# Expert stage of a post-LN transformer layer: the reciprocal root by Newton steps on VectorE, between normalisations of the other group

### Which function is being tuned?

```python
def _layernorm(h, g, b):
    mu = jnp.mean(h, axis=-1, keepdims=True)
    var = jnp.mean(jnp.square(h - mu), axis=-1, keepdims=True)
    return (h - mu) * jax.lax.rsqrt(var + LN_EPS) * g + b
...
topk_w, topk_idx = jax.lax.top_k(probs, TOP_K)
...
h = jnp.einsum('nc,ech->neh', x_flat, W1) + b1
h = _layernorm(h, g1, be1)
h = jax.nn.gelu(h, approximate=False)
expert_out = jnp.einsum('neh,eho->neo', h, W2) + b2
```

### What does the change do?

The reciprocal root of a group's variance is made on VectorE: the variance's bits are shifted right by one and subtracted from a constant, and three Newton steps of three operations follow, eleven operations on 128 x 4 values. GpSimd keeps only the scatters in its step. VectorE's step has another order: first the bias, statistics and variance of group g, then the four normalisations of g-1 with the first operations of g's root between them, then the rest of the root. The cast of the destinations and the sum of the gate move into that second half. VectorE's waits for `normed_ready`, its own signal, go.

```diff
             def expert_step(g):            # GpSimd
 
-                if g.within(GROUPS):
-                    pool.wait_ge(hidden_var_ready, g.number + 1)
-                    wait(pool, normed_ready, g.number - 1)
-                    pool.tensor_tensor(rstd[:, g.parity, :], var[:, g.parity, :], minus_half[:],
-                                       ALU.pow).then_inc(hidden_scale_ready, 1)
                 g = g.ahead(-2)
...
                 dve.wait_ge(hidden_ready, g.number + 1)      # VectorE, hidden_rows
-                wait(dve, normed_ready, g.number - 1)
...
                 for t in range(CHUNK):
                     then(dve.bn_aggr(mean_var[:, p, t, :], stats[:, p, t, :]))
                 sync(behind=CHUNK)
+                gate_rest(g)
+                sync()
+                dve.tensor_scalar(var[:, p, :], mean_var[:, p, :, 1], EPS, None, ALU.add).then_inc(hidden_var_ready, 1)
+
+            def destination(g):
+                p, q = g.parity, g.quarter
                 if not isinstance(g.number, int) or g.number >= 4:
                     dve.wait_ge(delivered[p], 16 * CHUNK * (g.pairs - 1))
                 then(dve.tensor_copy(dest[q][:], dest_f[:]))
-                then(dve.tensor_tensor(gate_part[:, 2, :], column_of(2), gate_part[:, 1, :], ALU.subtract))
-                sync(behind=2)
-                dve.tensor_scalar(var[:, p, :], mean_var[:, p, :, 1], EPS, None, ALU.add).then_inc(hidden_var_ready, 1)
+
+            def gate_rest(g):
+                then(dve.tensor_tensor(gate_part[:, 2, :], row_in[g.quarter][:, :, D + 2], gate_part[:, 1, :],
+                                       ALU.subtract))
+
+            def gate_sum_of(g):
+                dve.tensor_tensor(gate[g.quarter][:], gate_part[:, 0, :], gate_part[:, 2, :],
+                                  ALU.add).then_inc(gate_ready, 1)
+
+            def root_shift(g):
+                dve.wait_ge(hidden_var_ready, g.number + 1)
+                then(dve.tensor_scalar(root_bits[:], var[:, g.parity, :].bitcast(I32), 1, None,
+                                       ALU.logical_shift_right))
+
+            def root_guess(g):
                 sync()
-                dve.tensor_tensor(gate[q][:], gate_part[:, 0, :], gate_part[:, 2, :], ALU.add).then_inc(gate_ready, 1)
-
-            def norm_rows(g):
+                then(dve.tensor_scalar(root[:, 0, :].bitcast(I32), root_bits[:], -1.0, float(0x5f3759df),
+                                       ALU.mult, ALU.add))
+
+            def root_square(g, i, behind=0):
+                sync(behind)
+                then(dve.tensor_tensor(root_part[:, 0, :], root[:, i % 2, :], root[:, i % 2, :], ALU.mult))
+
+            def root_scale(g, i, behind=0):
+                sync(behind)
+                then(dve.scalar_tensor_tensor(out=root_part[:, 1, :], in0=root_part[:, 0, :], scalar=-0.5,
+                                              in1=var[:, g.parity, :], op0=ALU.mult, op1=ALU.mult))
+
+            def root_step(g, i, behind=0):
+                sync(behind)
+                out = root[:, 1 - i % 2, :] if i < 2 else rstd[:, g.parity, :]
+                a = dve.scalar_tensor_tensor(out=out, in0=root_part[:, 1, :], scalar=1.5, in1=root[:, i % 2, :],
+                                             op0=ALU.add, op1=ALU.mult)
+                if i < 2:
+                    then(a)
+                else:
+                    a.then_inc(hidden_scale_ready, 1)
+
+            def norm_row(g, t):
+                if not g.within(GROUPS):
+                    return
                 p = g.parity
-                dve.wait_ge(hidden_scale_ready, g.number + 1)
-                wait(dve, norm_turned, g.number - 1)
-                for t in range(CHUNK):
-                    a = dve.tensor_scalar(normed[p][:, t, :], hidden[p][:, t, :], mean_var[:, p, t, 0:1],
-                                          rstd[:, p, t:t + 1], ALU.subtract, ALU.mult)
-                a.then_inc(normed_ready, 1)
+                if t == 0:
+                    dve.wait_ge(hidden_scale_ready, g.number + 1)
+                    wait(dve, norm_turned, g.number - 1)
+                a = dve.tensor_scalar(normed[p][:, t, :], hidden[p][:, t, :], mean_var[:, p, t, 0:1],
+                                      rstd[:, p, t:t + 1], ALU.subtract, ALU.mult)
+                if t == CHUNK - 1:
+                    a.then_inc(normed_ready, 1)
 
             def expert_step(g):            # VectorE
-                if g.within(GROUPS):
-                    experts = load_experts(dve, registers, g.number)
-                if g.ahead(-1).within(GROUPS):
-                    norm_rows(g.ahead(-1))
-                if g.within(GROUPS):
-                    hidden_rows(g, experts)
+                last = g.ahead(-1)
+                if not g.within(GROUPS):
+                    for t in range(CHUNK):
+                        norm_row(last, t)
+                    return
+                hidden_rows(g, load_experts(dve, registers, g.number))
+                norm_row(last, 0)
+                root_shift(g)
+                norm_row(last, 1)
+                root_guess(g)
+                norm_row(last, 2)
+                root_square(g, 0)
+                norm_row(last, 3)
+                root_scale(g, 0)
+                destination(g)
+                root_step(g, 0, 1)
+                root_square(g, 1)
+                gate_sum_of(g)
+                root_scale(g, 1)
+                root_step(g, 1)
+                root_square(g, 2)
+                root_scale(g, 2)
+                root_step(g, 2)
```

More of the change, by code:

```diff
@@ L243, in post_ln_moe_layer @@
         gate_part = sb2("gate_part", [P, 3, CHUNK])
+        root_bits = sb2("root_bits", [P, CHUNK], I32)
+        root = sb2("root", [P, 2, CHUNK])
+        root_part = sb2("root_part", [P, 2, CHUNK])
         dest = [sb2(f"dest{i}", [P, CHUNK], U32) for i in range(4)]
@@ L1349, in expert_step @@
-            def expert_step(g):
-                if g.within(GROUPS):
-                    experts = load_experts(dve, registers, g.number)
-                if g.ahead(-1).within(GROUPS):
-                    norm_rows(g.ahead(-1))
-                if g.within(GROUPS):
-                    hidden_rows(g, experts)
-            per_step = 3 * CHUNK + 6
+            def gate_rest(g):
+                then(dve.tensor_tensor(gate_part[:, 2, :], row_in[g.quarter][:, :, D + 2], gate_part[:, 1, :],
+                                       ALU.subtract))
@@ L1358, in _ @@
+            per_step = 3 * CHUNK + 16
             walk_groups(dve, GROUPS, expert_step, 0, 1,
```

### What did one profiled run look like?

How to read it: one execution, slowest core, us unless ns; L and a number is a source line. 1 busy time by engine, 2 the same in 40 slices (tenths; PEclk the granted TensorE clock), 3 DMA queues, 4 the chain that set the end, 5 groups by cost and what they waited for, 6 DMA issues and landing times.

```text
span 690.1 us, 13159 instructions
## 1 busy us (share of the span) xinstructions
PE 528.1 (77%) x2981; PEld 423.0 (61%) x2982; DVE 457.5 (66%) x2100; ACT 361.0 (52%) x815; POOL 380.1 (55%) x397
## 2 busy tenths in 40 slices
PE   5899999999899999999841497788878887840000
PEld 3777777877677777777531386777777776740000
DVE  3666888788687788888654376556665565524984
ACT  3657656675566666656330164545455555430445
POOL 0001154444554444555567268888888887876873
PEclk9999999999999999999955598988798978755555
DMA  4000110112111111111613323332233223106652
GB/s 143 1 1 16 47 48 29 67 39 71 48 45 55 36 68 44 48 48 47 215 36 115 83 78 86 87 87 78 82 86 87 81 77 82 42 29 224 230 186 92
DMA packets 42557, 52.86 MB, mean 77 GB/s; under 512 B 8912, under 2 KB 30070, under 8 KB 42385
## 3 DMA queue, kind: packets, MB, share of 16 engines
q1 hardware_dynamic: 31506, 31.12, 15.5%
q0 software_dynamic: 8704, 17.06, 7.4%
q10 hardware_dynamic: 2304, 4.20, 1.6%
HBM read 30.03 MB, written 23.36 MB: 77 GB/s over the span
## 4 chain that ended last, share of the span: by engine, by line
PE 44%; POOL 18%; issue 16%; DVE 13%; ACT 3%; DMA 2%; DVEq 1%; POOLq 1%; SPq 0%; ACTq 0%
POOL expert_rows L494 11%; PE turned L586 8%; PE value_sum L603 7%; PE scores L544 4%; PE scores L546 4%; PE scores L545 4%; POOL rstd L487 4%; PE work L562 3%; POOL routed_rows L458 3%; PE value_sum L546 2%; PE value_sum L544 2%; PE work L565 2%; PE value_sum L545 2%; DVE hidden L1312 2%; DVE x_all L1370 1%
## 5 line engine op out<-in xcount | busy, mean ns | idle before, releaser
L458 POOL DMA_INDIRECT routed_rows<-x,place x128 | 125.0, 977 | 90.1 <-DVE x L1172 52.8
L494 POOL DMA_INDIRECT expert_rows<-row_out,dest x144 | 144.4, 1003 | 40.8 <-issue 35.3
L1345 DVE TENSOR_SCALAR normed<-hidden,mean_var,rstd 128x128 f32<-128x128 f32 x144 | 44.9, 375 | 81.6 <-POOL rstd L487 81.6
L1074 DVE TENSOR_REDUCE minus_max<-scores 128x1 f32<-128x1024 f32 x64 | 78.1, 1221 | 19.8 <-PE scores L546 19.8
L836 ACT ACTIVATE probs<-scores,minus_max 128x1024 f32<-128x1024 f32 x64 | 72.0, 1125 | 22.4 <-DVE minus_max L1074 22.4
L586 PEld LDWEIGHTS turned<-ident,probs 128*128 128x128 f32 x512 | 58.5, 140 | 18.6 <-issue 9.5
L442 POOL TENSOR_TENSOR rstd<-var,minus_half 128x4 f32<-128x4 f32 x16 | 16.7, 1042 | 96.2 <-DVE var L1102 96.1
L586 PE MATMUL turned<-ident,probs 128*128 128x128 f32 x512 | 66.7, 273 | 2.9 <-ACT probs L836 2.9
L938 ACT COPY inT<-scores 128x512 f32<-128x512 f32 x36 | 21.1, 585 | 82.0 <-PE scores L753 82.0
L846 ACT COPY pT<-turned 128x512 f32<-128x512 f32 x64 | 37.2, 582 | 50.2 <-PE turned L586 50.2
L944 ACT ACTIVATE actT<-turned,g_cols 128x128 f32<-128x128 f32 x144 | 54.3, 462 | 11.9 <-PE turned L769 11.8
(11 more groups left out here) (200 smaller groups left out, 1249.2 us busy)
## 6 DMA issues: line engine op xcount, KB each, us to landing
row_in<-routed_rows SPq DMA_DIRECT2D x144, 66.0 KB
pair<-expert_rows SPq DMA_DIRECT2D x16, 512.0 KB, 4.3
x_tok<-in_L_attn_x_dram SPq DMA_DIRECT2D x8, 512.0 KB, 4.4
x_res<-in_L_attn_x_dram SPq DMA_DIRECT2D x16, 256.0 KB, 2.8
out_dram<-final ACTq DMA_DIRECT2D x16, 256.0 KB, 2.4
expert_rows<-row_out,dest POOLq DMA_INDIRECT x144
routed_rows<-x,place POOLq DMA_INDIRECT x128, 2.3
routed_rows<-pad_row SPq DMA_DIRECT2D x16, 66.0 KB, 1.9
```

The lines of the kernel that those rows point to most:

```text
L458: pool.indirect_dma_start(routed, bass.IndirectOffsetOnAxis(ap=place[rows_buffer(C, c)][:, s, t:t + 1], axis=0), x1[rows_buffer(C, c)][:, ...
L494: pool.indirect_dma_start(chosen, bass.IndirectOffsetOnAxis(ap=dest[g.quarter][:, t:t + 1], axis=0), row_out[g.parity][:, t, :], None, bou ...
L1074: dve.tensor_reduce(minus_max[:, j % 2:j % 2 + 1], scores[j % 2][:], AX.XY, ALU.max, negate=True).then_inc(max_ready, 1)
```

### What were the times without the change?

| | |
|---|---|
| time, median of three runs | 693.0 us (690.58 to 693.07) |
| span of the profiled execution, first to last instruction | 690.1 us |
| busy: TensorE, VectorE, ScalarE, GpSimd | 528.1, 457.5, 361.0, 380.1 us |
| the chain that ended last | PE 44%, POOL 18%, issue 16%, DVE 13% |
| idle time of VectorE ahead of the 144 normalisations, ended by the power | 81.6 us |
| granted TensorE clock, mean | 0.854 |

### What was predicted before the run?

The prediction took a chain through VectorE and TensorE, closing every step, as the bound: 7.0 us against 6.18, 30 us over 35 steps, plus 10 to 17 us for the lower clock, giving 736 us, range 714 to 758.

### Faster or slower?

Slower: a run takes 9.4% more time than it did.

| | before | after |
|---|---|---|
| time, median of four runs | 693.04 us (690.58 to 694.24) | 758.74 us (755.24 to 769.61) |
| ratio, 95% interval | | 1.0937 (1.0894 to 1.0979) |
| profiled execution: span, mean granted clock | 690.1 us, 0.854 | 767.8 us, 0.785 |
| first to last of the 36 groups' `hidden` in it | 390.53 to 603.48 us: 6.08 us a step | 390.25 to 681.65 us: 8.33 us a step |

The kernel became about 65 us slower. The profiled execution of after is the slowest of the four, 769.6 us at a mean granted clock of 0.785, against 755.2 to 760.8 us at 0.793 to 0.802 in the other three, by which the ratio goes; its steps are somewhat longer than theirs. Nearly all the difference of the two spans lies in the walk over the groups: it grew by 291.4 - 213.0 = 78 us, and so did the span.

What follows compares the result with a forecast made beforehand.

Steps and rivals of the forecast that it cites:

- What set the pace before: Expert stage before the change: GpSimd's four scatters plus the power were said to set the pace, 6.2 us a step.
- The order, not the Newton steps: VectorE's step: normalising g-1 behind group g's sums and statistics was expected to decide, closing a chain through TensorE every step.
- The ring at full clock: Chain from hidden through normalisation, turning and first product to next hidden: 7.0 us against 6.18, 30 us over 35 steps.
- the term for the clock: TensorE's part of the expert step: spells at the lower clock level were to add 0.3 to 0.5 us, 10 to 17 us altogether.
- Room on VectorE for the late root operations: VectorE's step: of eleven small added operations, seven come behind the last normalisation, and VectorE was said to have room.
- The other side: TensorE's first product runs ahead, the chain never closes, VectorE's 5.6 us a step sets the pace: 674 us; faster 0.06.

### Why was the prediction right in its cause and short on the clock?

The kernel went from 693.0 to 758.7 us, because VectorE now normalises group g-1 behind the bias and statistics of group g. TensorE's first product of g+1 stands behind the turning of g-1. So `hidden` (the first product with its bias), `normed` (the normalised rows), their turning, the first product and the next `hidden` form one chain that closes in every step, a ring. In the trace after the change, `hidden` waits 102.7 us for the first product in 33 steps; before, it waited for it only once, ahead of the first group. Of the loss, some 29 us are the ring at TensorE's full clock, and the rest is a lower granted clock, which the forecast of 736 us had priced too low; 758.7 us lies at the very edge of its range, 714 to 758.

- **What set the pace before: right.** Four scatters and the power on GpSimd were summed to 6.2 us a step. In the trace, 36 groups came every 6.08 us on average: the first three steps, with hardly a scatter yet, took 4.7 us, and the others 6.21 us. After the change GpSimd waits 138.7 us for rows.
- **The order, not the Newton steps: right, and shown.** Exchanging VectorE's two halves alone, with the power left on GpSimd, took 755 us (747 to 762). The Newton steps in the old order took 705.4 us against 691.45 us before. With VectorE's program left as changed and only TensorE's first product moved ahead of the turning, the kernel took 688.9 us, 0.46% under before. The last two together say that the Newton steps alone cannot explain the loss, and that the loss goes when the ring is opened.
- **The ring at full clock: right.** 7.0 us a step and 30 us in all were forecast. With extra matmuls in TensorE's idle time the granted clock was 0.99, the ring took 6.85 us, and the kernel 720.4 us, 29 us over before. From `hidden` to the end of the normalisations 4.0 us were forecast and 3.82 us measured, from there to the next `hidden` 3.0 and 3.03 us. The step over before is smaller than forecast in steady state (6.85 against 6.21 us), and the first steps, which GpSimd did not hold before, make up for it.
- **The step that failed: the size of the term for the clock.** 0.3 to 0.5 us a step, 10 to 17 us in all, were added for spells at the lower clock level, from the granted mean of 0.83 before. Measured were 758.7 - 720.4 = 38 us (35 us from the quickest run after the change). The 21 to 28 us that are missing in the term are about the 23 us by which 736 us was short. The clock of before was carried over as if the change left it alone. From the start of the turning to the end of the first product, which is 2.83 us at full clock, the mean step took 3.4 us before, 0.55 us more, so the term about fits that clock; after the change it took 4.4 us, and 5.13 us where all of it ran at the lower level. For the ring makes TensorE wait for the normalisation in every step, 1.4 to 2.3 us (57.1 us in 33 waits from 400 to 680 us; before, 35.8 us in 27 waits from 400 to 610 us), and the granted clock of the stage fell to 0.66. The matmuls put into this wait brought it to 0.99; over whole runs it is 0.785 to 0.802 after the change and 0.902 to 0.907 with them. The 38 us are what is left of the gain after anything that the six matmuls themselves cost; they ended ahead of the last normalisation, with TensorE idle for another 1 us in the step shown.
- **Room on VectorE for the late root operations: right.** Seven were said to come behind the last normalisation; the diff and the trace have eight. They end before the first product does: behind them VectorE still waited 3.1 us a step.
- **The other side: half right.** It was said that with the ring open the kernel takes 674 us at VectorE's pace of 5.6 us a step. With the first product moved ahead of the turning the step was 5.97 us and the time 688.9 us. VectorE did set the pace, but ahead of each `hidden` stood 0.72 us in which it waited for nothing that the profile shows. By the program that is the load of the experts' numbers into registers, which other waits had hidden and the sum had left out; the rest of the step, 5.25 us, was less than forecast.

What the root operations between the normalisations add to the ring is small. From the start of `hidden` to the end of the last normalisation the median step took 3.82 us after the change and 3.68 us with the order alone exchanged. These 0.14 us, with the cast of the destinations and the sum of the gate moved out of that stretch at the same time, make an estimated 5 us in 35 steps. The times of the two kernels (755.2 to 769.6 and 747.3 to 762.4 us) scatter too much to show it.

On the clock, the Trainium skill's page "TensorE: Matmul & The Clock Gate", section "What's actually happening", says that the throttled state is the default and that activity releases it. The trace agrees: in the last 68 us after the change, where TensorE had nothing to do, the granted clock was 0.50, and with matmuls added in the idle time of the expert stage it went from 0.66 to 0.99.

### What carries over to other kernels?

Before moving work of one engine to another place in its step, write down what each engine waits for in one turn, and look for a chain that closes within a step: if it is longer than the old step, it is the new pace, whatever the engines' busy shares say. A normalisation late in VectorE's step cost nothing once TensorE's next product did not stand behind it. And when a change makes TensorE wait in every step, price its part of the chain at both clock levels, not only at the mean of the trace before: here 5.13 and 2.83 us.

### What was not expected of the hardware?

- With idle times of 1.4 to 2.3 us in each step the granted clock was 0.66 over 270 us; six matmuls of 128x128 in them (1.60 us) took it to 0.99 and the kernel down by 38 us. Work whose result nobody uses made the kernel 5% faster.
- A reader of the busy share alone would not see the clock: TensorE was busy for 214.3 of 270 us (79%) at a granted 0.66 after the change, and for 139.6 of 180 us (78%) at 0.99 with the first product moved ahead of the turning. So the idle share alone does not set the clock either. The same work of a step took 0.79 x 8.33 = 6.6 us of busy time in the one and 0.78 x 5.97 = 4.6 us in the other. The window of the kernel with the first product moved ahead:
```profile
410.00:590.00 180.00, 139.64 (x968) 114.07 (x966) 152.01 (x1049) 97.33 (x271) 119.11 (x121) 0.99 0.32 85
```
- The load of four registers has no row in the profile. Where nothing else covers it, a gap stands between two VectorE instructions: 0.58 us ahead of `normed` where the load stands there, 0.63 us in most steps ahead of `hidden` where it stands there. That the gap is the load is read from the program's order. The Trainium skill's page "DMA: Bandwidth & Descriptors", section "Latency and other measured facts", gives a floor of about 600 ns for a `tensor_load`. The trace agrees, if the gap is the load: 0.58 and 0.63 us.
